# Graph convolution, four LSTM levels and a layer norm on one core: a half chunk's z in fp32, small loads on another DMA queue, another order of weights

## The diff under test

For chunk 0, half 0 alone, z is no longer split: ScalarE copies it out of PSUM in fp32 in two parts of four batch elements (`zf`, each 128x512, into the buffer `y`), the first as soon as the first four products of `gz/0.0` are done, and `gh/0.0` is one fp32 matmul for each part in place of three fp32r ones. The loads of adj, the two biases bg0 and bg1, Wg0, Wg1 and all of level 1 are issued by ScalarE on its own queue at the start. On SP the levels' weights come earlier among the loads of x: `ld/.2` before `xg/1.0`, `ld/.3` before `xg/1.1`. On TensorE the bias product `b0` goes first and `gz/0.1` comes before `gh/0.0`. The order on ScalarE, VectorE and TensorE differs from there on in all chunks, and the banks too; the number of tokens of the main work is the same.

```diff
@@ -35,227 +35,228 @@
 ORDER = {
     "SP": """
-        ld/.adj xf/0.0 xg/0.0 xg/0.1 ld/.bg ld/.w ld/.l1 ld/.2 xg/1.0 xg/1.1 ld/.3 ld/.4 ld/.post xt/0. xg/2.0
-        xg/2.1 xg/3.0 xg/3.1 xg/4.0 xt/1. xg/4.1 xg/5.0 st/0.08 xg/5.1 xt/2. st/0.88 xg/6.0 xg/6.1 st/1.08 xt/3.
-        xg/7.0 st/1.88 st/2.08 xt/4. xg/7.1 st/2.88 st/3.08 xt/5. st/3.88 st/4.08 xt/6. st/4.88 st/5.08 xt/7.
-        st/5.88 st/6.08 st/6.88 st/7.44 st/7.04 st/7.c2 st/7.e2 st/7.a2 st/7.82
+        xf/0.0 xg/0.0 xg/0.1 ld/.2 xg/1.0 ld/.3 xg/1.1 ld/.4 ld/.post xt/0. xg/2.0 xg/2.1 xg/3.0 xg/3.1 xg/4.0 xt/1.
+        xg/4.1 st/0.08 xg/5.0 xt/2. st/0.88 xg/5.1 xg/6.0 xg/6.1 st/1.08 xt/3. xg/7.0 st/1.88 st/2.08 xt/4. xg/7.1
+        st/2.88 st/3.08 xt/5. st/3.88 st/4.08 xt/6. st/4.88 st/5.08 xt/7. st/5.88 st/6.08 st/6.88 st/7.44 st/7.04
+        st/7.c2 st/7.e2 st/7.a2 st/7.82
     """,
     "PE": """
-        gz/0.0:01 b0/.:2 b1/.:3 gh/0.0:01 gz/0.1:23 gy/0.0:01 gh/0.1:23 gk/0.0:01 gy/0.1:23 gz/1.0:45 gk/0.1:23
-        x/0.100:670 gh/1.0:45 gz/1.1:23 x/0.102:167 x/0.101:045 x/0.103:230 gy/1.0:45 gh/1.1:67 wp/.:1 gk/1.0:45
-        gz/2.0:23 x/0.200:067 gy/1.1:01 x/1.100:645 x/1.101:723 x/0.210:0164 r/0.210 x/0.201:572 gh/2.0:01 gk/1.1:45
-        gz/2.1:01 gy/2.0:67 x/0.300:324 x/0.211:5367 r/0.211 x/0.310:2401 r/0.310 gk/2.0:67 x/0.301:532 x/1.102:401
...
+        b0/.:0 gz/0.0:23 b1/.:1 gz/0.1:45 gh/0.0:23 gy/0.0:23 gh/0.1:45 gk/0.0:23 gz/1.0:01 gy/0.1:45 x/0.100:672
+        x/0.101:364 gk/0.1:01 gh/1.0:23 gz/1.1:67 x/0.103:540 x/0.102:123 gy/1.0:01 gh/1.1:23 x/0.201:546 gk/1.0:01
+        gz/2.0:23 x/0.200:754 x/0.211:6017 r/0.211 x/1.100:235 x/0.210:4601 r/0.210 x/1.101:723 gy/1.1:01 gh/2.0:23
+        wp/.:5 x/0.301:467 x/0.300:014 gk/1.1:67 gz/2.1:45 gy/2.0:23 x/1.102:016 x/1.103:745 x/0.311:0123
...
     """,
     "ACT": """
-        ez/0.0 wh/.2 ez/0.1 wh/.3 ek/0.0 wh/.4 ez/1.0 ek/0.1 act/0.100g act/0.100i act/0.100o ez/1.1 th/0.100
-        act/0.101g act/0.102g act/0.101i act/0.102i act/0.101o act/0.102o th/0.101 th/0.102 act/0.103g act/0.103i
-        act/0.103o ek/1.0 ez/2.0 act/0.200g act/0.200i act/0.200o th/0.200 act/1.100g act/1.100i act/1.100o th/0.103
...
+        ld/.adj ld/.bg ld/.w ld/.l1 zf/0.0 zf/0.1 wh/.2 ez/0.1 wh/.3 wh/.4 ek/0.0 ez/1.0 act/0.100g act/0.100i
+        act/0.100o act/0.101g th/0.100 act/0.101i act/0.101o th/0.101 ek/0.1 ez/1.1 act/0.103g act/0.103i act/0.103o
+        act/0.102g th/0.103 act/0.102i act/0.102o th/0.102 act/0.201g act/0.201i act/0.201o th/0.201 ek/1.0 ez/2.0
...
     """,
     "DVE": """
-        bb/. zl/0.0 bc/. wg/. gb/. eh/0.0 wl/.2 zl/0.1 ey/0.0 eh/0.1 wl/.3 ey/0.1 el/0.0 wc/. zl/1.0 el/0.1 wl/.4
-        eh/1.0 c/0.100 zl/1.1 hm/0.100 hc/0.100 h/0.100 c/0.101 c/0.102 hm/0.101 hm/0.102 ey/1.0 hc/0.102 hc/0.101
-        h/0.102 h/0.101 eh/1.1 ws/. el/1.0 zl/2.0 c/0.200 ey/1.1 hm/0.200 c/0.103 hc/0.200 c/1.100 h/0.200 hm/0.103
...
+        bb/. wg/. gb/. bc/. wl/.2 eh/0.0 zl/0.1 ey/0.0 wl/.3 eh/0.1 wc/. el/0.0 wl/.4 ey/0.1 zl/1.0 c/0.100 hm/0.100
+        c/0.101 hc/0.100 h/0.100 hm/0.101 el/0.1 hc/0.101 eh/1.0 h/0.101 zl/1.1 c/0.103 hm/0.103 c/0.102 hc/0.103
+        h/0.103 hm/0.102 ey/1.0 hc/0.102 eh/1.1 c/0.201 h/0.102 hm/0.201 hc/0.201 el/1.0 h/0.201 zl/2.0 c/0.200
...
     """,
...
@@ -306,7 +307,7 @@
         "gz": {"gcn_sums": 1}, "gh": {"gcn_sums": 1}, "gy": {"gcn_sums": 1}, "gk": {"gcn_sums": 1},
         "w": {"w_sums": 1}, "a": {"a_sums": 1}, "b0": {"bias_sums": 1}, "b1": {"bias_sums": 1},
         "wp": {"wp_sums": 1},
-        "ez": {"z_ready": 1}, "ek": {"h2_hi_ready": 1}, "act": {"acts": 1}, "th": {"tanh_ready": 1},
+        "ez": {"z_ready": 1}, "zf": {"zf_ready": 1}, "ek": {"h2_hi_ready": 1}, "act": {"acts": 1}, "th": {"tanh_ready": 1},
         "sq": {"ssq1_ready": 1}, "ev": {"g_ready": 1}, "wh": {"w_hi_made": 2},
         "eh": {"h1_ready": 1}, "ey": {"y_ready": 1}, "el": {"h2_ready": 1}, "ig": {"ig_ready": 1},
         "fc": {"fc_ready": 1}, "c": {"c_ready": 1}, "hm": {"h_new": 1},
@@ -391,6 +392,8 @@
     kind, chunk, what = token
     if kind in ("x", "r"):
         return ("act", chunk, what + GATE_NAMES[gates_of(what)[j]]), "acts"
+    if token == ("gz", 0, "0"):
+        return ("zf", 0, str(j)), "zf_ready"
     by, name = {
                 "gz": ("zl", "z_lo_ready"),
                 "gh": ("eh", "h1_ready"), "gy": ("ey", "y_ready"),
@@ -502,6 +505,7 @@
         S = {name: ctx.enter_context(nc.semaphore(name)) for name in sorted(TOTALS)}
         masks_made = ctx.enter_context(nc.semaphore("masks_made"))
         warm_made = ctx.enter_context(nc.semaphore("warm_made"))
+        first_quad = ctx.enter_context(nc.semaphore("first_quad"))
 
         def counter():
 
@@ -570,10 +574,6 @@
             for kind, c, what in TOKENS["SP"]:
                 if kind == "ld":
                     loads = {
-                        "adj": ((adj_sb[:, :], adj_t),),
-                        "bg": ((bg0_rows[:, :], bg0),),
-                        "w": ((wg0_sb[:, :], wg0), (wg1_sb[:, :], wg1), (bg1_rows[:, :], bg1)),
-                        "l1": ((wih_sb[:, 0, :, :], w_ih[:, 0, :, :]), (bih_sb[:, :, :], b_ih), (bhh_sb[:, :, :], b_hh)),
                         "post": ((wl_sb[:, :, :], w_l1), (bl_rows[:, :], b_l1)),
                     }
                     for p in range(1, LEVELS):
@@ -653,17 +653,35 @@
         def _(act):
             fresh = counter()
             for kind, c, what in TOKENS["ACT"]:
-                if kind == "wh":
+                if kind == "ld":
+                    (name,) = COUNT[kind, c, what]
+                    for dst, src in {
+                        "adj": ((adj_sb[:, :], adj_t),),
+                        "bg": ((bg0_rows[:, :], bg0),),
+                        "w": ((wg0_sb[:, :], wg0), (wg1_sb[:, :], wg1), (bg1_rows[:, :], bg1)),
+                        "l1": ((wih_sb[:, 0, :, :], w_ih[:, 0, :, :]), (bih_sb[:, :, :], b_ih), (bhh_sb[:, :, :], b_hh)),
+                    }[what]:
+                        act.dma_start(dst, src).then_inc(S[name], 16)
+                elif kind == "wh":
                     p = int(what)
 
                     if at := fresh(f"lstm_loaded{p}", ("ld", None, what)):
                         act.wait_ge(S[f"lstm_loaded{p}"], at)
                     for w, hi, lo in weight_parts(p):
                         nc.scalar.activation(hi, w, ACT.Copy, scale=WSCALE).then_inc(S["w_hi_made"], 1)
+                elif kind == "zf":
+                    q = int(what)
+                    if q == 0:
+                        act.wait_ge(first_quad, 1)
+                    elif at := fresh("gcn_sums", ("gz", 0, "0")):
+                        act.wait_ge(S["gcn_sums"], at)
+                    nc.scalar.activation(y[:, q * QUAD:(q + 1) * QUAD, :],
+                                         gcn_bank(("gz", 0, "0"))[:, q * QUAD:(q + 1) * QUAD, :],
+                                         ACT.Copy).then_inc(S["zf_ready"], 1)
                 elif kind == "ez":
                     half = int(what)
 
-                    if at := fresh("gcn_sums", ("gz", c, what), *([("gh", *half_before(c, half))] if c or half else [])):
+                    if at := fresh("gcn_sums", ("gz", c, what), *([("gh", *half_before(c, half))] if c else [])):
                         act.wait_ge(S["gcn_sums"], at)
                     nc.scalar.activation(z_hi[:, :, :], gcn_bank(("gz", c, what)), ACT.Copy).then_inc(S["z_ready"], 1)
                 elif kind == "ek":
@@ -828,7 +846,7 @@
 
                     if at := fresh("z_ready", ("ez", c, what)):
                         dve.wait_ge(S["z_ready"], at)
-                    if c or half:
+                    if c:
 
                         if at := fresh("gcn_sums", ("gh", *half_before(c, half))):
                             dve.wait_ge(S["gcn_sums"], at)
@@ -1079,10 +1097,11 @@
 
                         if at := fresh("w_loaded", ("ld", None, "w")):
                             pe.wait_ge(S["w_loaded"], at)
-                        if at := fresh("wg0_made", ("wg", None, "")):
-                            pe.wait_ge(S["wg0_made"], at)
-                        if at := fresh("z_lo_ready", ("zl", c, what)):
-                            pe.wait_ge(S["z_lo_ready"], at)
+                        if (c, half) != (0, 0):
+                            if at := fresh("wg0_made", ("wg", None, "")):
+                                pe.wait_ge(S["wg0_made"], at)
+                            if at := fresh("z_lo_ready", ("zl", c, what)):
+                                pe.wait_ge(S["z_lo_ready"], at)
                     elif kind == "gy":
 
                         if at := fresh("h1_ready", ("eh", c, what)):
@@ -1094,6 +1113,11 @@
                     if kind == "gh":
                         for k, bank in enumerate(BANKS[token]):
                             some = slice(k * QUAD, (k + 1) * QUAD)
+                            if (c, half) == (0, 0):
```

(62 more changed lines are left out.)

315 lines of the change are left out of this document (143 added, 172 removed).

## What the kernel has to compute

```python
def _lstm_last(Wih, Whh, bih, bhh, xs):          # xs [N, p, H]; gates i, f, g, o
    bias = bih + bhh
    def step(carry, x_t):
        h, c = carry
        g = x_t @ Wih.T + h @ Whh.T + bias
        i, f, gg, o = jnp.split(g, 4, axis=-1)
        c = jax.nn.sigmoid(f) * c + jax.nn.sigmoid(i) * jnp.tanh(gg)
        h = jax.nn.sigmoid(o) * jnp.tanh(c)
        return ((h, c), None)
...
def _L0_gnn_ref(x, adj, Wg0, bg0, Wg1, bg1, Wih, Whh, bih, bhh):
    h = jax.nn.relu(jnp.einsum('ts,bsh->bth', adj, x @ Wg0 + bg0))
    h = jax.nn.relu(jnp.einsum('ts,bsh->bth', adj, h @ Wg1 + bg1))
    Bv, Tv, Hd = h.shape
    for p in range(1, MAX_SKIP + 1):             # p = 1, 2, 3, 4
        nw = Tv // p
        wins = h[:, :nw * p, :].reshape(Bv * nw, p, Hd)
        last = _lstm_last(Wih[p - 1], Whh[p - 1], bih[p - 1], bhh[p - 1], wins)
        idx = jnp.arange(nw) * p + (p - 1)
        h = h.at[:, idx, :].set(last.reshape(Bv, nw, Hd))
    return h
...
x = _layernorm(x + _L0_gnn_ref(...), axis=-1)
x = _layernorm(x + _L1_gnn_ref(x, W, adj, bias), axis=-1)   # diag, upper and lower part of adj, one weight each
```

## Where the time went without the edit

| what | value |
| --- | --- |
| time, median of 3 runs | 722.04 us (721.69 to 722.73) |
| the profiled execution's own time | 721.19 us |
| its span, first to last instruction | 719.3 us |
| mean granted TensorE clock | 0.996 of full speed |
| PE busy | 706.8 us (98%), 3774 matmuls |
| DVE busy | 604.6 us (84%) |
| ACT busy | 538.4 us (75%) |
| POOL busy | 101.8 us (14%) |
| HBM read, written | 19.22 MB, 8.39 MB |
| share of the chain that ended last | PE 93%, ACT 4%, POOL 1%, DMA 1%, DVE 1%, issue 1% |

### One profiled run, no edit

One profiled execution on the slowest core, in us unless ns is written; L12 is line 12 of the kernel. 1 busy time (PEld: TensorE's weight loads), 2 busy tenths in 40 slices (PEclk: granted clock), 3 DMA queues, 4 the chain that ended last, 5 costly groups with the idle time before them and its releaser, 6 DMA issues.

```text
span 719.3 us, 10625 instructions
## 1 busy us (share of the span) xinstructions
PE 706.8 (98%) x3774; PEld 459.0 (64%) x3774; DVE 604.6 (84%) x1206; ACT 538.4 (75%) x1200; POOL 101.8 (14%) x110
## 2 busy tenths in 40 slices
PE   7999999999999999999999999999999999999996
PEld 5886755575767656785577555766785555655563
DVE  4799888798989887798889897799698988779896
ACT  2676786769777787759749876867787978687995
POOL 1000000000111010013101010231202310022465
PEclk9999999999999999999999999999999999999998
DMA  6501000020112000021010000120010001000302
GB/s 192 178 31 31 1 1 1 0 89 1 31 59 88 1 31 1 0 55 58 36 30 0 30 1 1 43 81 25 30 59 1 30 30 60 1 31 3 115 29 88
DMA packets 8836, 28.27 MB, mean 39 GB/s; under 512 B 1232, under 2 KB 2640, under 8 KB 7760
## 3 DMA queue, kind: packets, MB, share of 16 engines
q1 hardware_dynamic: 8784, 27.61, 11.2%
HBM read 19.22 MB, written 8.39 MB: 38 GB/s over the span
## 4 chain that ended last, share of the span: by engine, by line
PE 93%; ACT 4%; POOL 1%; DMA 1%; DVE 1%; issue 1%; POOLq 0%; SPq 0%; ACTq 0%
PE ps L1134 14%; PE ps L1135 14%; PE ps L1136 14%; PE ps L1108 11%; PE ps L1148 7%; PE ps L1149 7%; PE ps L1150 7%; PE ps L1161 3%; PE ps L1163 3%; PE ps L1173 3%; PE ps L1174 3%; PE ps L1162 2%; ACT room L735 2%; PE ps L1097 1%; PE ps L1099 1%; PE ps L1098 1%
## 5 line engine op out<-in xcount | busy, mean ns | idle before, releaser
L702 ACT ACTIVATE gate<-ps,gate_bias 128x512 f32<-128x512 f32 (+1 forms) x504 | 294.1, 645 | 66.6 <-PE ps L1150 56.6
L1134 PE MATMUL ps<-h_hi,wih_hi 128*128 128x512 f16 (+1 forms) x408 | 142.1, 348 | 0.0
L1135 PE MATMUL ps<-h_lo,wih_hi 128*128 128x512 f16 (+1 forms) x408 | 141.8, 348 | 0.0
L1136 PE MATMUL ps<-h_hi,wih_lo 128*128 128x512 f16 (+1 forms) x408 | 141.8, 348 | 0.0
L640 POOL TENSOR_TENSOR rstd<-ssq,minus_half 128x2 f32<-128x2 f32 x64 | 59.3, 942 | 485.1 <-ACT junk_act L719 484.8
L711 ACT ACTIVATE gate<-cell 128x512 f32<-128x512 f32 (+1 forms) x144 | 83.9, 589 | 42.6 <-DVE cell L893 27.6
L1148 PE MATMUL ps<-prev_hi,whh_hi 128*128 128x512 f16 (+1 forms) x288 | 99.8, 347 | 0.0
L1149 PE MATMUL ps<-prev_lo,whh_hi 128*128 128x512 f16 (+1 forms) x288 | 99.8, 347 | 0.0
L1150 PE MATMUL ps<-prev_hi,whh_lo 128*128 128x512 f16 (+1 forms) x288 | 99.8, 347 | 0.0
L735 ACT ACTIVATE room<-ps,rstd 128x384 f32<-128x384 f32 x128 | 77.0, 601 | 15.0 <-POOL rstd L640 14.8
L1134 PEld LDWEIGHTS ps<-h_hi,wih_hi 128*128 128x128 f16 x408 | 39.9, 98 | 39.9 <-issue 6.9
(11 more groups left out here) (94 smaller groups left out, 1268.7 us busy)
## 6 DMA issues: line engine op xcount, KB each, us to landing
xt<-x_lanes SPq DMA_DIRECT2D x8, 1024.0 KB, 4.8
xg<-x SPq DMA_DIRECT2D x15, 512.0 KB, 3.7
out<-v SPq DMA_DIRECT2D x14, 512.0 KB, 2.6
...
```

Of the source, the lines that this page charges most:

```text
L702: nc.scalar.activation(gate[c % STREAMS][slot_of(unit)][:, g, 0:w], ps[:, BANKS["x", c, unit][j], 0:w], ACT.Tanh if g == GG else ACT.Sigmo ...
L1134: nc.tensor.matmul(o, w_hi[:, g, :], x_hi, start=True, stop=False)
L1135: nc.tensor.matmul(o, w_hi[:, g, :], x_lo, start=False, stop=False)
L1136: last = nc.tensor.matmul(o, w_lo[:, g, :], x_hi, start=False, stop=s == 0)
```

## Forecast, written ahead of the run

The prediction took the body as bound by TensorE without a gap, leaving the first 26 us to gain in. It summed 1.5 + 1.8 + 0.4 - 0.4 to about 3 us off, 719.2 us, between 717.2 and 721.6.

## Timing with the edit

New time over old: 1.0065, so slower.

The kernel after takes 726.85 us (median of 6 runs, 726.2 to 727.61), the kernel before in the same job 722.62 us (6 runs, 721.69 to 722.93). The ratio is 1.0065, with a 95% interval of 1.0053 to 1.0076: the change makes the kernel slower by 4.2 us. The profiled execution after took 726.76 us, with a span of 724.5 us.

The account below looks back on a forecast made before the run.

Parts of the forecast that it names:

- The gain lies in the first 26 us, where 5.0 us are idle: Start, 4.8 to 26.1 us: TensorE's work, products at about 1.8 us per eight, fills 16.3 of 21.3 us, 5.0 idle.
- The three terms of 1.5, 1.8 and 0.4 us less 0.4: Start: Wg0 wait filled 1.5, level-3 weights' wait 1.8, x's load sooner 0.4, less fp32 `gh/0.0` 0.4; about 3 us off.
- `gz/0.1` (adj times x, the second half) fills TensorE's wait for the parts of Wg0, 1.5 us off: Start: `gz/0.1`, which ran at 12.08 after a 1.50 us wait for Wg0's parts, moves into that wait; 1.5 us off.
- The level-3 weights no longer end a wait, 1.8 us off: Start, before `gk/0.1`: SP is free about 5 us sooner, so level-3 weights no longer end that wait; 1.5 to 2 off.
- fp32 for `gh/0.0` costs 1.8 us instead of 1.4: Start, TensorE: `gh/0.0` in fp32 takes 1.8 instead of 1.4 us by the products' spacing, 0.4 us on.
- x's load starts 0.4 us sooner: Start, loads: x's first load starts 0.4 us sooner, counted as 0.4 us off.
- An order of the same tokens can hardly gain in a body without a gap, so only the start matters: Body: TensorE is busy 140.00 of 140 us, so reordering hardly gains; the change's worth lies in the first 26 us.
- The condition at the end of the prediction's sum: Body and tail: about 3 us off, 719.2 us, holds if they keep their few waits.
- The strongest way to the other side: Start and body: shared load engines, later first x, VectorE held by weights, new body waits; 3 us lost, 1 more, 723.0 us.

## Review

### Why the prediction was wrong

The prediction was 719.2 us, between 717.2 and 721.6, and faster with a chance of 0.71. The kernel after takes 726.85 us against 722.62 before, slower by 0.65% (ratio 1.0065, 1.0053 to 1.0076). It lies outside the range, and on the other side.

**The main cause** is the new order behind the start. It puts the last layer's 16 products for chunk 0 closer together (from 158.1 to 197.6 us, before from 158.2 to 219.3) and GpSimd's small power (the first layer norm's `rstd`, 128x2 elements) beside unbroken rows of VectorE operations, most of them with two SBUF inputs. There an operation that mostly takes 0.7 to 0.9 us takes 2.1 to 2.8 us, ScalarE waits for it (1.86 and 1.84 us in the two largest cases), and TensorE for ScalarE. That the new order behind the start loses the time is shown from both sides: with the new start and the old order behind it the kernel took 722.83 us, with the old start and the new order behind it 728.94 us. Then ScalarE's wait for the power was taken away, by leaving out the first layer norm's power of -1/2 in both kernels. The new order then took 720.08 us and the old one 720.46, and the 4.2 us between the medians were gone. The profiles leave more: when TensorE's order is counted in its 445 product groups (one token each), the new order loses 4.7 us from the 54th group to the end, of which 2.6 went with the wait and 2.1 stayed.

Step by step:

- *The gain lies in the first 26 us, where 5.0 us are idle.* It failed in its size. The three terms of 1.5, 1.8 and 0.4 us less 0.4 add up to 3.3, from which about 3 was taken, and came to 0.0. The idle time was too large as well: TensorE's named waits there are 3.38 us, and about 1 us of the 5.0 comes from giving the first eight products of `gz/0.0` 1.8 us, where they took 2.78. The 11th product group starts at 24.05 us before and after. With the new start and the old body the kernel took 722.83 us, ratio 1.0004 (0.9986 to 1.0021).
- *`gz/0.1` (adj times x, the second half) fills TensorE's wait for the parts of Wg0, 1.5 us off.* The wait went, for `gh/0.0` now takes fp32 z and needs no parts of Wg0. But `gz/0.1` had stood between `gh/0.0` and `gy/0.0`, where it covered VectorE's elementwise part, and its move laid that bare: a new wait of 1.40 us at 15.23. The bias product of Wg1 now stands ahead of `gz/0.1` and waited 2.11 us for its load, which landed 7.13 us after its issue. I asked what the moved product would fill, and not what it had covered. Named waits between 5 and 26 us were 0.67 + 1.50 + 0.59 + 0.62 = 3.38 us before and are 2.11 + 1.40 = 3.51 us after.
- *The level-3 weights no longer end a wait, 1.8 us off.* The mechanism was right: their load and their splits left the chain, and TensorE is without a gap from 15.23 us to the gate product at 24.05. The gain was spent on the two new waits. With the first products, and the parts of VectorE and ScalarE beside them, put back in their old places, the bias product `b0` still first, the new loads and the fp32 z kept, and the old body behind them, the kernel took 721.10 us, ratio 0.9976 (0.9961 to 0.9991), and its first gate product started at 24.31 instead of 25.86 us. The start had a gain in it, and the new order of its products lost it.
- *fp32 for `gh/0.0` costs 1.8 us instead of 1.4.* Right: the chain shows 1.73 us.
- *x's load starts 0.4 us sooner.* It is issued at 0.79 instead of 1.22 us, but with the bias product `b0` now in front, `gz/0.0` started later, at 5.44 instead of 4.72 us.
- *An order of the same tokens can hardly gain in a body without a gap, so only the start matters.* This step failed, and decided the direction. The reason bounds a gain, not a loss. TensorE was busy 140.00 of 140 us because everything in front of it came in time with some slack, and a new order can use the slack up. With the old start and the new body the kernel took 728.94 us, ratio 1.0081 (1.0052 to 1.0110), of which 2.1 us are a wait of that splice; from the 54th group to the end its profile has 619.0 us, against 614.2 before. The condition at the end of the prediction's sum, that body and tail keep their few waits, carried all the risk and had no price.
- *The strongest way to the other side: the start's 3 us are lost and the new order adds waits in the body, 1 us more, 723.0 us.* It named what happened, but the new order's loss behind the 54th group is 4.7 us and not 1.

The rule on GpSimd's ports in the Trainium skill, "SBUF — State Buffer", section "Who interferes with whom", is that a VectorE instruction with two SBUF inputs contends with a GpSimd instruction that reads SBUF, and that in contention the one that comes later fully blocks. The trace agrees for the one at 176.30: it ended at 178.83, behind a row of four two-input operations of VectorE that ended at 178.28. It isn't the whole. The other long ones had copies with one SBUF input in their rows as well, and all of them outlasted several instructions. The powers of 2.07, 2.53 and 2.84 us in the kernel after, and those of 3.05 and 4.08 us in the two runs of the next paragraph, ended 0.53 to 0.58 us after the last instruction of VectorE's row, behind which VectorE paused or read PSUM. At 160.12, inside a row of the same kind, the same power took 1.02 us and ended 0.58 us after the end of one instruction of the row. What lets it in early in one place and late in the other is open.

Also open are the 2.1 us that the new order keeps without ScalarE's wait. Two waits of 0.4 us each are named there, for VectorE's `y` and for a gate of ScalarE; the rest has no name in the trace. The new order also has new PSUM banks, and no run changed the one without the other, so that the banks aren't ruled out for this rest. And the length of a power isn't fixed by the order alone: with a start 2.9 us earlier, and the same order behind it, one near 305 us went from 1.25 to 3.05 us, though it started at the same place beside VectorE's instructions (within 0.02 us), and the body gave back 1.8 us between the 54th and the 353rd group. With three tokens moved in the kernel after, the power at 160 us took 4.08 us instead of 1.02, and the kernel 730.64 us. So what the powers cost here is the sum over the places that this order happened to hit, and not a price per power.
